# Eight-core transformer block: where turned query and key parts wait for their store, and the order of reloads around it

## What was changed

The turned tile of the even groups moves from `KS[:, 1]` to the last four places of `QS`, that of the odd groups stays in `KS[:, 2]`. The load of the second tile's keys of COS and HYP, `load_keys(1, 1)`, moves from the attention block into the projection, behind the store of group 1 and a wait for it. In the attention block the queries of the second tile of COS and HYP are issued first, and the store of the fourth group behind them.

```diff
 def turned_parts(k):
-    return k["KS"][:, 1:3, :, :].rearrange("p i (q a) t -> p i q a t", q=2)
+    even = k["QS"][:, NG:QPLACES, :, :].rearrange("p i g t -> p (i g) t")
+    return [x.rearrange("p (q a) t -> p q a t", q=2) for x in (even, k["KS"][:, 2, :, :])]
 
 def store_parts(sp, k, d, m):
-    TS, t = turned_parts(k)[:, m % 2, :, :, :], slice(m * QT, (m + 1) * QT)
+    TS, t = turned_parts(k)[m % 2], slice(m * QT, (m + 1) * QT)
...
@@ projection, SyncE
                         store_parts(sp, k, d, old)
+                    if m == 3:
+                        sp.wait_ge(parts_stored[1], 16 * PART_DMAS)
+                        load_keys(sp, k, d, 1, 1)
                     if m == 2:
                         sp.wait_ge(parts_stored[0], 16 * PART_DMAS)
                         load_keys(sp, k, d, 0, 1)
...
@@ projection, VectorE (and ScalarE alike)
-                    v.tensor_copy(TS[0:2 * HW3, m % 2, 0, :, u * P:(u + 1) * P],
+                    v.tensor_copy(TS[m % 2][0:2 * HW3, 0, :, u * P:(u + 1) * P],
...
@@ attention, SyncE
-                store_parts(sp, k, d, NGRP - 1)
                 sp.wait_ge(k["parts_stored"][0], 16 * PART_DMAS * (NGRP // 2))
-                load_keys(sp, k, d, 1, 1)
                 load_later_queries(1, COS_G)
                 load_later_queries(1, HYP_G)
+                store_parts(sp, k, d, NGRP - 1)
                 load_keys(sp, k, d, 0, 0)
                 load_first_queries(sp, k, d, 0)
                 store_largest(0)
```

More of the change, by code:

```diff
@@ L434, in store_parts, with load_group_queries @@
                          TS[r0:r1, qk, :, :]).then_inc(k["parts_stored"][m % 2], 16)
+def load_group_queries(sp, k, d, qt, g, q_place):
+    p = q_place[qt, g]
+    load_queries(sp, k, d, qt, slice(G * g, G * g + G), slice(p, p + 1), k["q_loaded"][p])
 def load_first_queries(sp, k, d, half):
@@ L832, in evacuate @@
                         act.wait_ge(parts_stored[m % 2], 16 * PART_DMAS * (m // 2))
-                    a.copy(TS[0:2 * HW3, m % 2, 1, :, u * P:(u + 1) * P],
+                    a.copy(TS[m % 2][0:2 * HW3, 1, :, u * P:(u + 1) * P],
                            tk_bank[0:2 * HW3, :].rearrange("p (a t) -> p a t", t=P)).then_inc(evk_done, 1)
@@ L838, in evacuate_queries @@
                     act.wait_ge(tq_done, i + 1)
-                    a.copy(TS[0:2 * HW3, m % 2, 0, :, u * P:(u + 1) * P],
+                    a.copy(TS[m % 2][0:2 * HW3, 0, :, u * P:(u + 1) * P],
                            tq_bank[0:2 * HW3, :].rearrange("p (a t) -> p a t", t=P)).then_inc(evq_done, 1)
@@ L1142, in load_later_queries @@
                         wait_scores(old_g, old_qt)
-                    p = q_place[qt, g]
-                    load_queries(sp, k, d, qt, slice(G * g, G * g + G), slice(p, p + 1), q_loaded[p])
+                    load_group_queries(sp, k, d, qt, g, q_place)
                 def store_largest(qt):
```

## The program it belongs to

```python
x = x + ln(attention(ln(x)))          # T = 2048 tokens, C = 256, 16 heads of 16
x = x + ln(experts(ln(x)))            # soft mixture, 16 experts x 16 slots

def attention(x):
    q, k, v = split(x @ qkv_w.T); q, k = rotary(q), rotary(k)
    heads 0-5:   softmax(q @ k.T / 4 + causal) @ v
    heads 6-9:   inner = q @ k.T - sqrt(1/c + |q|^2) * sqrt(1/c + |k|^2)
                 arg = max(-c * inner, 1 + 1e-7)
                 softmax(1 / (1e-6 + arccosh(arg) / sqrt(c)) + causal) @ v
    heads 10-15: softmax(4 * unit(q) @ unit(k).T + causal) @ v
    return merge(heads) @ proj_w.T + proj_b
```

## Baseline

| what | value |
|---|---|
| time, median of 3 runs | 822.74 us |
| profiled execution: its own time | 824.19 us |
| span of its slowest core (core 4) | 822.4 us |
| spans of all cores | 813.3 to 822.4 us |
| busy: TensorE / VectorE / ScalarE / GpSimd | 79% / 65% / 83% / 75% |
| mean granted TensorE clock, core 4 | 0.860 |

### Its profile

The page is one execution under the profiler, slowest core; times in us unless marked ns, Lnnn a source line. Parts: engine busy times, 40 slices in busy tenths (PEclk is TensorE's granted clock), DMA queues, the critical chain, the costliest instruction groups (busy, mean ns, idle before and its releaser), DMA issues. The chain is left out here.

```text
span 822.4 us, 10684 instructions; the slowest of 8 cores (813.3 to 822.4 us)
## 1 busy us (share of the span) xinstructions
PE 651.3 (79%) x3680; PEld 272.0 (33%) x3680; DVE 534.8 (65%) x1056; ACT 686.6 (83%) x811; POOL 618.3 (75%) x507
## 2 busy tenths in 40 slices
PE   5787566887978886977888987878887767778996
PEld 3455532222222232221223222322332323215884
DVE  3978754667666676675676766755758762445964
ACT  4566777999999999999999999989797989886543
POOL 4667535787885798787686797898987898485893
PEclk9979587989878997799998999969779977889886
DMA  4005687981000003000000001300000000000601
GB/s 121 27 0 126 139 201 138 176 147 55 9 13 13 8 6 89 1 0 22 1 1 0 1 1 52 58 0 2 14 13 1 14 13 1 14 0 1 143 1 51
DMA packets 35683, 34.41 MB, mean 42 GB/s; under 512 B 7662, under 2 KB 34862, under 8 KB 35118
## 3 DMA queue, kind: packets, MB, share of 16 engines
q1 hardware_dynamic: 35630, 33.74, 18.9%
HBM read 25.96 MB, written 7.77 MB: 41 GB/s over the span
## 5 line engine op out<-in xcount | busy, mean ns | idle before, releaser
L1828 DVE TENSOR_REDUCE k_mxp<-b_side 128x1 f32<-128x512 f32 (+3 forms) x384 | 221.7, 612 | 124.9 <-PE b_side L1282 85.0
L1408 ACT ACTIVATE b_E<-b_score 128x1024 f32<-128x1024 f32 (+1 forms) x240 | 210.1, 892 | 24.8 <-PE b_score L1242 15.2
L1242 PE MATMUL b_score<-k_QS,k_KS 102*128 102x512 bf16 (+1 forms) x480 | 152.6, 391 | 67.0 <-ACT b_E L1408 56.5
L1539 POOL TENSOR_TENSOR b_EH<-b_A 128x1024 f32<-128x1024 f32 (+3 forms) x80 | 130.3, 1638 | 87.9 <-DVE b_A L1840 87.6
L1282 PE MATMUL b_side<-k_KS,k_QS 102*128 102x512 bf16 (+3 forms) x384 | 146.3, 402 | 49.4 <-DVE k_mxp L1828 29.9
L1555 POOL TENSOR_TENSOR b_A<-b_A,b_M 128x1024 f32<-128x1024 f32 (+3 forms) x80 | 161.3, 2032 | 24.7 <-ACT b_A L1458 12.7
L1545 POOL TENSOR_TENSOR b_A<-b_A,b_EH 128x1024 f32<-128x1024 f32 (+3 forms) x80 | 160.7, 2040 | 2.3 <-ACT b_EH L1432 2.3
L1265 PE MATMUL b_out<-b_E,k_V 128*17 128x512 f32 (+1 forms) x960 | 131.7, 624 | 0.4 <-ACT b_E L1408 0.4
L1840 DVE TENSOR_SCALAR b_A<-b_side 128x512 f32<-128x512 f32 (+1 forms) x160 | 95.5, 633 | 27.8 <-PE b_side L1294 26.6
L1282 PEld LDWEIGHTS b_side<-k_KS,k_QS 102*128 102x128 bf16 x384 | 38.0, 102 | 182.6 <-DVE k_mxp L1828 117.5
L1242 PEld LDWEIGHTS b_score<-k_QS,k_KS 102*128 102x128 bf16 x480 | 43.3, 104 | 157.4 <-ACT b_E L1408 109.5
(11 more groups left out here) (307 smaller groups left out, 999.8 us busy)
## 6 DMA issues: line engine op xcount, KB each, us to landing
parts<-k_KS SPq DMA_DIRECT2D x8, 768.0 KB
k_QS<-parts SPq DMA_DIRECT2D x72, 64.0 KB
b_M<-m_dram SPq DMA_DIRECT2D x4, 1024.0 KB, 5.9
k_KS<-parts SPq DMA_DIRECT2D x8, 384.0 KB
i_X<-x SPq DMA_DIRECT2D x4, 512.0 KB, 3.5
k_KS<-parts SPq DMA_DIRECT2D x8, 256.0 KB
c_w<-w SPq DMA_DIRECT2D x4, 512.0 KB, 7.1
k_QS<-parts SPq DMA_DIRECT2D x12, 128.0 KB
```

The source lines that it names most:

```text
L1242: ins = t.matmul(score[half][:, x, c0:QT], keys(g, h, kb * P, P), stack[0:KROWS, h, c0:QT], start=True, stop=not masked)
L1408: a.activation(E[:, n % 2, 2 * half:2 * half + 2, c0:QT], score[half][:, :, c0:QT], ACT.Exp).then_inc(e_ready, 1)
L1539: g_.tensor_tensor(hyp_tile(EH, n, half), x, x, ALU.mult).then_inc(sq_done, 1)
L1828: v.tensor_reduce(mxp[:, j * G + h, c:c + 1], src[:, 0:wide], AX_X, ALU.min if g == HYP_G else ALU.max).then_inc(side_free, 1)
```

## Measured

About level: a run takes 0.46% less time than it did.

| | before | after |
|---|---|---|
| median of 13 runs | 822.79 us | 820.5 us |
| ratio after / before | | 0.9954, 95% interval 0.994 to 0.9968 |
| profiled execution: its own time | 824.19 us | 817.3 us |
| span of its slowest core (core 4) | 822.4 us | 815.5 us |
| spans of all cores | 813.3 to 822.4 us | 808.6 to 815.5 us |

A ratio of 0.9954 on 822.79 us is 3.8 us less, between 2.6 and 4.9.

The account below looks back on a forecast made before the run. ScalarE was taken to set the attention's end: of its 4.60 us idle time some 0.4 us might stay for GpSimd, so 822.7 - 4.2 = 818.5 us, range 814.5 to 822.0, with 0.97 for a move within 2%.

Parts of the forecast that it names:

- TensorE's 7.52 us wait for queries: Early attention, from 119.4 us: TensorE's stand for the queries of COS's second tile, 7.52 us, was to go entirely.
- the 4.60 us: First hyperbolic pair: ScalarE's idle time ahead of three exponentials, 2.02 + 1.59 + 0.99 us, taken as what the change could win.
- When the queries land: Start of the attention: queries issued first, near 109.2 us; COS landed near 116 and HYP near 120 us, before TensorE asks.
- What is kept: First hyperbolic pair: GpSimd's results come at the old time and may keep some 0.4 us of ScalarE's idle time.
- One for one: From the eighth slice on ScalarE is busy in nine tenths or more, so its gain moves the attention's end equally.
- The rival: Attention queue: fourth store, about 8 us later, delays largest scores; hyperbolic chain waits about 6 us, 824.5 us; no separate chance.

## Review

### Why the prediction was right, and where it was off

The forecast was 818.5 us, 4.2 us less than before, and a move within 2%. Measured was a ratio of 0.9954, which is 3.8 us less (2.6 to 4.9). The main cause of the gain is that ScalarE no longer waits for scores of the second tile of 512 queries, whose loads now land in time: the time from its 8th to its 12th exponential of the plain heads, which holds this wait, fell from 10.5 to 6.8 us on the mean of the eight cores. The gain was still there at its last plain exponential, which came 4.6 us earlier, counted from the 8th; the kernel with only the new place of the turned parts, where the wait was still 10.1 us, came 0.7 us earlier there.

- **What bound the stage.** It was said that TensorE's 7.52 us wait for queries would go, and that only the 4.60 us that ScalarE lost behind it counted. This held. After the change TensorE still stands still for 4.34 us at the same place, now for ScalarE, which is busy with the roots of the first pair of hyperbolic heads. With only the keys loaded early, TensorE waited 4.1 us for queries on core 4, and core 4's ScalarE lost nothing by it. Counting TensorE's wait would have forecast nearly twice the gain.
- **When the queries land.** Those of the plain heads (the group COS) were expected near 116 us and those of the hyperbolic heads (HYP) near 120, before TensorE asks. For COS nothing contradicts it: no wait was left on any core. HYP's were late on core 4 alone, where TensorE waited 0.97 us at no cost to ScalarE; the eighteen issues took 8.97 us there, not 7.71, and 7.6 to 8.1 us on the other cores.
- **What is kept.** Some 0.4 us were left for GpSimd, whose results come at their old time. Core 4 shows 0.42 us, and 0.23 for TensorE beside it, which the sum did not have.
- **The size.** The mis-sized term is the 4.60 us: it was read on one core and taken for the chip. The stretch that holds it varied from 8.5 to 11.9 us by core before, and was 6.8 us on all of them after, so the cores gained between 1.7 and 5.1 us, 3.7 on the mean (core 4: 4.1). The spread does not belong to certain cores: core 7 had the shortest stretch before (8.5 us) and the longest, 11.0 us, with only the new place of the turned parts. What sets it stays open. Read on core 7 the same idle time would have been 2.12 us and on core 1 5.70 us, so that 4.2 us came so near was in part luck.
- **One for one.** The prediction took it that what ScalarE gains moves the end, because ScalarE is busy in nine tenths or more from the eighth slice on. That reading holds up to the 26th of the 40 slices; behind it 9, 8 and 7 alternate. The gain was kept all the same (3.9 us at the 24th exponential, 4.6 at the last). The other way, with 15 more DMAs ahead of the queries, the stretch grew by 9.5 us and the time by 8.6 us at least. In all kernels the mean from the 24th exponential to the last is 587 to 589 us, so one for one is shown to within 1 or 2 us and not closer.
- **The rival.** It was feared that the fourth store, now some 9 us later, would delay the load of the largest scores and cost the hyperbolic chain some 6 us. Little of that came. On core 4 GpSimd stood still for 5.49 us at its first use of them, 2.79 before, and ScalarE behind it for 2.49 us, but over the eight cores GpSimd's wait was 3.2 us (3.1 before). ScalarE waited 0.7 us longer for GpSimd between its 12th and 24th exponential and 0.6 us less for TensorE, and the stretch did not grow (27.2 to 27.0 us). With the keys left in the attention and only the store moved it did: GpSimd waited 5.4 us on the mean, ScalarE 3.1 us for it, and the stretch took 29.1 us.
- **Which part did it.** Either half lifts most of the first wait: the early keys alone 3.0 of 3.7 us, the moved store alone all of it, of which 1.8 us are left at the 24th exponential and 3.3 at the last. The new place of the turned parts alone changed nothing (10.1 us for the same four exponentials, 105.6 us for the projection). With the early keys alone the ratio of the times was 0.9979, with the store moved alone 0.9967; both intervals reach beyond 1, and at the last plain exponential the two stand at 3.2 and 3.3 us less, so which half is worth more at the end stays open.

The two profiled executions differ by 6.9 us, more than the change is worth. On core 4, 4.0 us of that lie in the tail behind the start of the last plain exponential, 68.5 us before and 64.5 after, where the change does nothing. Busy time of TensorE, its weight loads, VectorE, ScalarE and GpSimd, then TensorE's granted clock, DMA share and GB/s of core 4 from 755 us on, before and then after (the spans end at 822.4 and 815.5 us, so the second row of each holds unlike amounts of work):

```profile
755.00:790.00 35.00, 32.44 (x182) 27.78 (x179) 27.84 (x69) 14.75 (x39) 25.79 (x38) 0.87 0.39 84
790.00:825.00 35.00, 23.27 (x121) 18.72 (x119) 16.26 (x48) 12.89 (x30) 18.40 (x22) 0.72 0.09 30
```

```profile
755.00:790.00 35.00, 31.70 (x185) 27.34 (x186) 30.92 (x71) 16.34 (x43) 28.59 (x39) 1.00 0.41 84
790.00:825.00 35.00, 15.67 (x95) 12.17 (x93) 12.44 (x42) 10.74 (x27) 15.41 (x20) 0.86 0.09 30
```

TensorE got a lower mean granted clock there in the execution before (0.87 and 0.72) than in the one after (1.00 and 0.86); that this makes the 4.0 us is not shown. The first input, too, reached core 4 at 7.48 us in the profile after and at 4.15 us before, which works the other way. So stages are compared from a mark within them, and over all cores.

### What to carry to other kernels

Price a removed wait on the engine that sets the pace of the stage, and not on the engine that shows the wait: here a wait of 7.0 us of TensorE (mean of the eight cores, 5.6 to 8.5) was worth 3.7 us of ScalarE. When a large store is moved behind loads, list what stands behind it in the same queue, and look for a gap, such as SyncE's between two stores, in which some of that queue can go out earlier. Take the size of a stall from all cores: by core its removal gave between 1.7 and 5.1 us, and the one core that was read in detail was also the one with by far the longest wait for the largest scores.

### What the runs showed of the hardware

- How long a DMA takes to issue does not tell when what stands behind it arrives. Fifteen loads took 2.93 and 3.91 us to issue in the kernel before (core 4). Put ahead of the queries, they moved the end of the queries' issue by 7.6 us on core 0 and the scores by 9.8 us (TensorE's wait 8.41 to 18.22 us). The Trainium skill (Perfetto Trace Analysis, DMA Instruction — HWDGE (DVE, Sync)) says that the data movement lies outside the span that the profiler shows for such an instruction; the traces agree.
- A large store ahead in SyncE's queue held up a small store behind it. From SyncE's store of the largest scores (8 KB) to the issue of the load that waits for it 3.2 us passed on the mean of the eight cores before (1.8 to 4.3), 3.8 after, with the fourth store closer ahead of it (3.3 to 5.5), and 5.3 with only that store moved (3.3 to 6.4). The Trainium skill (DMA: Bandwidth & Descriptors, Queues, rings and completion order) has the descriptors of a queue consumed in ring order on each DMA engine; this agrees.
- The tail behind the attention took between 62 and 71 us on the cores of one and the same kernel (with only the new place of the turned parts, 62.0 to 71.4), a spread of more than twice what the change is worth.
